# Last layer-0 chunk reordered on TensorE, VectorE and ScalarE; one inverse root for tiles 8 to 15, turned side by side in two PSUM banks

## The edit

No arithmetic is added or dropped except one inverse root. The parts:

- DVE: the inverse root and statistics of tiles 8 to 11 leave the last chunk; one `inverse_root(slice(8, 16))` stands where that of 12 to 15 was. The end of the chunk is put in another order, and `onto_stream(NC - 2)` moves behind `remote_out(NC - 1, 0)`. Of the rows of `xn` DVE now makes four tiles (10, 11, 14, 15) in place of two.
- PE: `turn(46)` goes ahead of `remote(6)`, `weigh(46)` ahead of `project(6)`; the logits of tiles 0 to 7, `turn_x1(2)`, and the logits of tiles 8 to 11 go later; four `keep_warm` products are dropped; `turn_x1(3)` writes bank 7, right behind `turn_x1(2)` in bank 6, and `keys_values(4)` comes behind the logits.
- ACT: `evacuate_xT(1, 1)` goes behind the last exponents, `keys_values(0)` to `(3)` go ahead of all of `normalise1(2)` and `(3)`.
- SP: the store of tiles 8 to 11 of `xn` waits for DVE's half too.

```diff
@@ ACT
-                act.copy(xnT[:, b, WIN + o:WIN + o + 512], bank[6 if layer else i % 2][:]).then_inc(s_xTs, 1)
+                act.copy(xnT[:, b, WIN + o:WIN + o + 512], bank[(6 + i // 3) if layer else i % 2][:]).then_inc(s_xTs, 1)
...
-                act.wait_ge(s_rstd, (2, 2, 3, 4)[i])
+                act.wait_ge(s_rstd, (2, 2, 3, 3)[i])
...
-                if n == NC - 1:
-                    evacuate_xT(1, 1)
...
-            normalise1(2, range(8, 12))
-            keys_values(0)
+            evacuate_xT(1, 1)
             remote(NC - 1)
-            keys_values(1)
+            for g in range(4):
+                keys_values(g)
+            normalise1(2, range(8, 10))
+            normalise1(3, range(12, 14))
             evacuate_xT(1, 2)
-            keys_values(2)
-            normalise1(3, (13, 15))
             evacuate_xT(1, 3)
...
-            keys_values(3)
             keys_values(4)
@@ PE, in the last chunk
                 weigh(g + 2)
+                if not more:
+                    turn(g + 4)
                 if n:
                     remote(n - 1)
...
-                if n == NC - 1:
-                    pe.wait_ge(s_xTs, 5)
-                    turn_x1(1)
-                turn(g + 4)
...
                 weigh(g + 3)
                 turn(g + 5)
-                if n:
+                if n and more:
                     project(n - 1)
                 if not more:
-                    pe.wait_ge(s_xTs, 6)
-                    logits(1, "Wgate", range(0, 8), M0).then_inc(s_lg, 1)
+                    pe.wait_ge(s_xTs, 5)
+                    turn_x1(1)
                 weigh(g + 4)
@@ PE, behind the chunks
+            project(NC - 2)
+            weigh(NU - 1)
             pe.wait_ge(s_sub, NU)
             pe.wait_ge(s_parts, 8)
             keys_values(0)
-            weigh(NU - 1)
+            pe.wait_ge(s_x1, NC - 1)
+            turn_remote(NC - 1)
+            pe.wait_ge(s_xTs, 6)
+            logits(1, "Wgate", range(0, 8), M0).then_inc(s_lg, 1)
+            remote(NC - 1)
             keys_values(1)
-            keep_warm(3, 4)
-            pe.wait_ge(s_lgread, 2)
-            turn_remote(NC - 1)
-            keep_warm(3, 2)
-            pe.wait_ge(s_x1, NC - 1)
-            remote(NC - 1)
             sum_kv(0)
             project(NC - 1)
-            turn_x1(2)
             keys_values(2)
             sum_kv(1)
-            logits(1, "Wgate", range(8, 12), bank[5])
             keys_values(3)
             sum_kv(2)
-            pe.wait_ge(s_xn, 5)
+            keep_warm(3, 2)
+            pe.wait_ge(s_lgread, 2)
+            turn_x1(2)
+            pe.wait_ge(s_x1, NC)
             turn_x1(3)
+            logits(1, "Wgate", range(8, 12), bank[5])
+            logits(1, "Wgate", range(12, 16), bank[5][:, 4 * E:]).then_inc(s_lg, 1)
             keys_values(4)
-            logits(1, "Wgate", range(12, 16), bank[5][:, 4 * E:]).then_inc(s_lg, 1)
             sum_kv(3)
@@ DVE, in the last chunk
-                if n == NC - 1:
-                    dve.wait_ge(s_x1, NC - 2)
-                    statistics(range(8, 12))
-                    spread(slice(8, 12))
...
-                if n:
+                if n and more:
                     onto_stream(n - 1)
@@ DVE, behind the chunks
+            local_sums(NC - 1)
+            local_heads(NC - 1)
             remote_out(NC - 1, 0)
+            onto_stream(NC - 2)
+            remote_out(NC - 1, 1)
+            local_turned(NC - 1)
+            near_part(NC - 1)
+            dve.wait_ge(s_x1, NC - 2)
+            statistics(range(8, 12))
             dve.wait_ge(s_lg, 2)
             read_logits(first, bank[6])
-            local_sums(NC - 1)
-            remote_out(NC - 1, 1)
-            local_heads(NC - 1)
-            local_turned(NC - 1)
-            near_part(NC - 1)
             mixed(NC - 1)
             dve.wait_ge(s_x1, NC - 1)
             statistics(range(12, 14))
+            aggregate(range(8, 14))
             onto_stream(NC - 1)
             dve.wait_ge(s_x1, NC)
             statistics(range(14, 16))
-            spread(slice(12, 16))
-            for t in (12, 14):
-                last = dve.tensor_scalar(xn[:, t, :], x[:, t, :], mv[:, t, 0:1], rstd[:, t:t + 1], ALU.subtract, ALU.mult)
-            last.then_inc(s_xn, 1)
+            aggregate(range(14, 16))
+            own.wait()
+            inverse_root(slice(8, 16))
+            for i in (2, 3):
+                for t in (4 * i + 2, 4 * i + 3):
+                    last = dve.tensor_scalar(xn[:, t, :], x[:, t, :], mv[:, t, 0:1], rstd[:, t:t + 1], ALU.subtract, ALU.mult)
+                last.then_inc(s_xn, 1)
```

20 lines of the change are left out of this document (13 added, 7 removed).

## What the kernel has to compute

```python
xn = _layernorm(x)
x = x + _L0_attn_ref(xn, ...) + _L0_ffn_ref(xn, ...)
xn = _layernorm(x)                        # the seam
x = x + _L1_attn_ref(xn, ...) + _L1_ffn_ref(xn, ...)
# L1 attention: k = elu(xn @ Wk + bk) + 1; v = xn @ Wv + bv; kv = k.T @ v summed over all tokens
# L1 experts: gout = xn @ Wgate + bgate; topv, topi = top_k(gout, 2); every token goes to two experts
```

## Baseline

| | |
|---|---|
| Median of 3 runs | 373.73 us (372.53 to 373.87) |
| Profiled execution | 372.24 us, its span 370.4 us |
| Busy share of the span | PE 86%, DVE 63%, ACT 49%, POOL 41% |
| Granted clock of TensorE, mean | 0.967 |
| The seam, from the last chunk's last scores to the first gather of layer 1 | about 169 to 210 us of the span |
| Expert tiles of layer 1 | from about 214 us on |

### Its profile

The page is one execution under the profiler, slowest core; times in us unless marked ns, Lnnn a source line. Parts: engine busy times, 40 slices in busy tenths (PEclk is TensorE's granted clock), DMA queues, the critical chain, the costliest instruction groups (busy, mean ns, idle before and its releaser), DMA issues.

```text
span 370.4 us, 11512 instructions
## 1 busy us (share of the span) xinstructions
PE 318.9 (86%) x4024; PEld 276.5 (75%) x4024; DVE 233.0 (63%) x722; ACT 180.0 (49%) x517; POOL 152.1 (41%) x203
## 2 busy tenths in 40 slices
PE   0867899999999899896878979999999999999800
PEld 0556677878998778675655569999999999999800
DVE  4758878782115699997588868875664444444416
ACT  1536466466556665646358633333334444444304
POOL 9130774010001787430122264545458875543320
PEclk9999999999999999999899699999999999999975
DMA  7990114002651101012011368788788888997046
GB/s 222 354 317 10 45 45 135 13 2 73 178 159 30 51 23 45 4 58 87 32 58 56 127 213 275 249 235 260 229 264 272 295 277 280 295 282 250 26 128 226
DMA packets 36664, 57.23 MB, mean 155 GB/s; under 512 B 4320, under 2 KB 15904, under 8 KB 36608
## 3 DMA queue, kind: packets, MB, share of 16 engines
q1 hardware_dynamic: 31840, 46.14, 40.2%
q0 software_dynamic: 4192, 9.31, 7.7%
q10 hardware_dynamic: 576, 1.05, 0.9%
HBM read 46.59 MB, written 9.90 MB: 152 GB/s over the span
## 4 chain that ended last, share of the span: by engine, by line
PE 69%; DVE 14%; issue 6%; ACT 5%; DMA 4%; POOL 1%; SPq 1%; ACTq 0%; DVEq 0%; POOLq 0%
PE bank L1297 19%; PE bank L1279 9%; PE bank L1306 4%; PE bank L1085 4%; PE bank L1071 4%; PE bank L1005 3%; PE bank L978 3%; DVE rmax L1501 3%; PE bank L858 2%; DVE shared L1505 2%; DMA cb<-in_cb 2%; PE bank L1028 2%; PE bank L1252 1%; PE bank L925 1%; PE bank L905 1%
## 5 line engine op out<-in xcount | busy, mean ns | idle before, releaser
L1297 PE MATMUL bank<-kf,shared 128*128 128x128 f32 x624 | 76.1, 275 | 0.0
L1297 PEld LDWEIGHTS bank<-kf,shared 128*128 128x128 f32 x624 | 73.3, 192 | 0.4
L543 POOL DMA_INDIRECT y_rows<-rows,to x39 | 39.0, 999 | 49.7 <-DVE rows L1755 48.3
L832 ACT ACTIVATE we<-bank,bcol 128x128 f32<-128x128 f32 x78 | 24.4, 363 | 53.6 <-PE bank L1297 53.6
L1747 DVE SCALAR_TENSOR_TENSOR we<-bank,bcol,we 128x128 f32<-128x128 f32 x78 | 23.7, 346 | 40.2 <-ACT we L832 40.1
L537 POOL DMA_INDIRECT rows<-xn_rows,from x39 | 37.6, 965 | 19.1 <-issue 11.3
L1279 PE MATMUL bank<-xtT,shared 128*128 128x128 f32 x312 | 41.4, 276 | 0.9 <-ACT xtT L800 0.7
L1279 PEld LDWEIGHTS bank<-xtT,shared 128*128 128x128 f32 x312 | 38.0, 192 | 1.5 <-ACT xtT L800 0.9
L1501 DVE TENSOR_REDUCE rmax<-bank 128x8 f32<-128x512 f32 (+2 forms) x48 | 30.1, 628 | 13.3 <-PE bank L978 10.4
L817 ACT ACTIVATE kexp<-bank,bcol 128x128 f32<-128x128 f32 x78 | 24.4, 363 | 29.0 <-PE bank L1279 29.0
L1726 DVE SCALAR_TENSOR_TENSOR kf<-bank,bcol,kexp 128x128 f32<-128x128 f32 x78 | 23.9, 347 | 20.6 <-ACT kexp L817 19.6
(11 more groups left out here) (249 smaller groups left out, 643.2 us busy)
## 6 DMA issues: line engine op xcount, KB each, us to landing
shared<-in_w1s SPq DMA_DIRECT2D x39, 512.0 KB, 4.7
shared<-in_w1s SPq DMA_DIRECT2D x39, 256.0 KB, 4.2
we<-in_we SPq DMA_DIRECT2D x8, 514.0 KB, 3.6
xn_rows<-xn SPq DMA_DIRECT2D x8, 256.0 KB, 2.3
x<-in_x SPq DMA_DIRECT2D x4, 256.0 KB, 3.5
xs_rows<-kf POOLq DMA_DIRECT2D x4, 256.0 KB, 7.7
y_rows<-kf POOLq DMA_DIRECT2D x4, 256.0 KB, 10.4
w1s<-in_w1s SPq DMA_DIRECT2D x2, 512.0 KB, 15.0
```

What stands on the lines that cost most here:

```text
L543: pool.indirect_dma_start(out=y1_rows, in_=ysb[:, i % 4, :], in_offset=None, out_offset=bass.IndirectOffsetOnAxis(ap=to1[:, i:i + 1].bitca ...
L832: last = act.activation(sil2[:, (k - 1) % 2, a, :], bank[(1, 3)[(k - 1) % 2]][:, P * a:P * a + P], ACT.Silu, bias=bias(e, 4 + a))
L1297: mm = pe.matmul(bank[(1, 3)[(k - 1) % 2]][:, P * f:P * f + P], wglb[:, (k - 1) % 4, a, P * f:P * f + P], zT2[:, (k - 1) % 2, a, :], start ...
```

## A guess before measuring

DVE's chain ahead of `best` was taken as the bound: 2.55 + 4.8 - 0.52 - 0.5 = 6.3 us, less 0.2 behind it, 6.1. That takes the median from 373.73 to 367.6 us, range 365.8 to 369.9.

## On the chip

Faster: a run takes 1.4% less time than it did.

The changed kernel takes 368.36 us (median of four: 371.44, 368.42, 368.30, 365.71) against 373.64 for the kernel before on the same chip (372.53 to 373.87): ratio 0.9862, 95% interval 0.9815 to 0.9909. Forecast were 367.6 us, range 365.8 to 369.9. The profiled execution is the slowest of the four (371.44) and is left out of the ratio. It was timed in two more batches, unaltered: 369.32 against 372.31 (0.9908, 0.9871 to 0.9945) and 369.28 against 373.59 (0.9894, 0.9847 to 0.9941). So the gain is between 3.0 and 5.3 us, by the batch; the three intervals overlap, so the batches don't contradict each other.

What follows compares the result with a forecast made beforehand.

Steps and rivals of the forecast that it cites:

- 1, the root: DVE's separate inverse root of tiles 8 to 11 goes: gain 2.55 us, the wider remaining root costing nothing.
- 2, the waits: DVE's four waits from 172.86 to 185.11 us, 5.1 in all: gain 4.8 us, bounds 2.5 and 5.1.
- 3, two more rows of `xn` on DVE: Two more rows of `xn` on DVE, ahead of `best`, cost 0.52 us, hidden by nothing.
- 4, POOL's adds: POOL's adds beside DVE's root and `mix`: one meeting more, costing 0.5 us, bounds -0.5 and 1.0.
- 5, the second logits: PE's second logits are done at 184.7, DVE's search over tiles 0 to 7 at 185.1: cover 0.4 us, no cost.
- 6, the prefix sums: PE's work ahead of the prefix sums is done at 189.2, DVE's count at 190.1: cover 0.9 us.
- Behind `best`: POOL's adds of pairs 4 to 7 meet DVE's two-operand steps in other places: 0.2 us off the gain.
- Rival B: PE's clock falls elsewhere, from about 180.7 us: 1.2 to 1.6 us lost, 368.8 to 369.2 us; chance 0.17.
- Rival C: DVE's waits for `project` and the remote half's product come back: 2.3 us lost, 369.9 us; chance 0.12.
- D: Slower than before: ACT's `keys_values(3)`, ahead of the norm, delays rows and logits; 375.7 us at 10 us lateness; chance 0.04.
- E: DVE's chain doesn't set the end; first expert tiles wait for weights or stored rows: 373 us; chance 0.05.

Runs made afterwards that it cites:

- b2: The kernel before, unaltered, timed against itself and profiled a third time: 373.51 us against 372.96, ratio 1.0019.
- a1: The changed kernel unaltered, timed and profiled again: 369.32 us; its repetition, a1_third, 369.28 us.
- a3: The changed kernel with the inverse root of tiles 8 to 11 back ahead of `mix` of chunk 6: 371.04 us, ratio 0.9949 to the kernel before.
- a4: The changed kernel with POOL's adds for key pairs 2 and 3 cut to one column, leaving work out: 367.02 us, ratio 0.983 to the kernel before.
- v1: The changed kernel with key pairs 0 to 3 summed by accumulated PE products without POOL's adds: 367.81 us, ratio 0.9846 to the kernel before.
- k1: The changed kernel with both turns of tiles 8 to 15 in one PSUM bank: 371.39 us, one execution.
- a2: The changed kernel with seven idle PE products in place of two ahead of the turns (the warm version): 367.51 us; repeated, 366.87 us.
- d1: The changed kernel with DVE adding chunk 6's product and doing the first remote half ahead of chunk 7's local part: 367.01 us, one execution.
- v2: The changed kernel with all POOL key adds moved to PE, ACT's fourth pair later, prefix sums earlier, two idle products dropped: 364.61 us, ratio 0.9782.

## Review

### Why the prediction was right, and where its sum was off

All distances but the first row are behind the end of the last shift.

| | before | before, b2 | forecast | change, first | change, a1 |
|---|---|---|---|---|---|
| last shift starts, from the span's start | 168.39 | 168.87 | as before | 170.43 | 169.89 |
| `mix` of chunk 6 | 3.86 | 3.87 | under 0.3 | 0.15 | 0.15 |
| `mix` of chunk 7 | 12.57 | 11.16 | - | 5.43 | 5.43 |
| root ends | 18.97 | 17.58 | 12.2 | 12.31 | 12.30 |
| `best` starts | 19.64 | 18.24 | 13.3 | 13.49 | 13.48 |
| first gather | 40.96 | 39.58 | 34.8 | 36.98 | 34.35 |
| gather to the last expert product | 142.24 | 142.27 | - | 143.10 | 144.63 |
| half clock in the seam | 175.0 to 178.4 | none | none | 184.8 to 191.7 | none up to 200.3 |

*1, the root.* 2.55 forecast. Putting it back (a3) costs 3.2 us at `best`, 2.55 and 0.6 of waits. That eight tiles are no dearer than four held as well: 2.46 us where no POOL add is near (a4).

*2, the waits.* From shift to root DVE stands still for 0.42 us, near the 0.3 forecast, so 4.7 of the 5.1 in the earlier trace rows are gone; taken were 4.8. The order alone removes most of them (a3, with the root back, still waits only for 1.0). The forecast read the rows as four waits; the third, 1.2 us in the earlier trace rows, is two, of 0.8 and 0.4, which leaves the sum as it is. With the other terms as measured that is 2.55 + 4.7 - 0.51 - 0.46 = 6.3 us; found at `best` are 6.15. But here lies the size that was off. 5.1 us is what that one execution of before had, and b2, at the full clock through its seam, has 3.6. From b2 the sum is 2.55 + 3.2 - 0.51 - 0.46 = 4.8, and 4.76 is measured (18.24 to 13.48). So the term is 4.7 against an execution that loses its clock at 175 and 3.2 against one that doesn't, and I had priced the first as if it were every one.

*3, two more rows of `xn` on DVE, 0.52.* No run tells their price apart. In a1 `best` follows the root's end by 1.18 us, and before by 0.67: 0.51 more, as taken.

*4, POOL's adds.* Forecast was one meeting more at 0.5; two in the root cost 0.92 together (a4), so 0.46 for one more. The forecast's other figure, all of the add's 0.72 for a meeting, is too high: the two steps started 0.06 and 0.19 us into their adds in the first profile, ended with them, and paid 0.51 and 0.41; a step that starts with the add would pay 0.55 (0.72 less its own 0.17).

*5, the second logits.* The cover of 0.4 us held at full clock (a1, no wait). It was passed in v1, where ACT was 1.1 us late, and in the change's first execution, where the clock was low: 0.39 us. Two banks save PE 0.72 us of standing still (k1).

*6, the prefix sums.* At full clock they are in time: PE waits 0.42 us for DVE's count, not DVE for PE:

```profile
191.71 0.23 PE L895 MATMUL bank<-chosen_bf,cb 128*128 128x128 bf16 x1 [0.42 <-DVEq L1671]
```

The cover was not the 0.9 of the forecast, because PE is ready later than forecast (20.8 against 20.2 us behind the shift).

Behind `best` I had reckoned with 0.2 lost; the stretch to the gather is 20.87 us in a1 and 21.34 in b2, so 0.47 was gained instead: 5.2 us at the gather. That is not a steady gain. It hangs on which of DVE's steps meet POOL's adds: a2's repetition has 21.39 at full clock, with one such meeting more.

*Rival B* is real and was undersized. The lower level stood in the seam in the change's first profile, in a3 and in k1. In the first it begins at 184.8, 0.4 us behind an idle gap of PE of 1.5 us, and costs 2.6 us at the gather (36.98 against 34.35); forecast was 1.2 to 1.6. PE's own lateness was forecast well: its prefix sums start at 23.17 in place of 20.79, where a1 was ready for them, 2.4 us, for which I had 0.8 + 1.7 = 2.5. The cover was not: it is 0.42 us (the row above) in place of 0.4 + 0.9, which gives 2.0, and 1.93 is measured. The other 0.70 are the two POOL adds met behind the prefix sums (a1), for which I had nothing. With the idle gap cut to 0.44 us (a2) two profiles show no half clock there, and the medians are 1.8 and 2.4 us lower.

*Rival C* did not come: DVE waits 0.20 us for the product and not at all for `project`, in place of 2.6. *D* did not decide anything in the change: ACT's fourth pair is done 0.9 us ahead of the root's end, not 1.5. But its mechanism is half of what stopped v1. *E* fell: a gather that comes earlier ends the kernel earlier, though not by all of it, and where only POOL's adds were made short (a4) `best` and gather moved together, by 0.92 and 0.93 us.

*What is given back.* The forecast's sum ended at the gather. Behind it the expert loop takes 0.7 to 1.0 us longer than before in the profiles of the change and its variants without a half clock in the first expert tiles (143.1 for the change, 143.0 for a2, 143.2 for d1, against 142.24, 142.15 and 142.27 for before; only a3, with the root back, has 142.63), and 2.4 us longer where the lower level falls there (a1 from 213.9 to 217.4, a1_third; the window from 213.1 to 216.5 is above, 0.62). The third expert tile then starts 9.0 us behind the first's product, against 7.2 and 7.4 where it does not. The 0.9 us come up in steps, 0.1 to 0.3 us each at the first, fourth, eighth and twelfth expert tile and 0.2 at the last; between the thirteenth tile and the last but one both kernels keep the same pace. Of the 0.9 us part stands at DVE's scaled rows: the profile's waits of PE from 205 us on name them for 1.9 us in the change and 1.5 in b2 (in all, times, longest):

```profile
PE bank L1253 <- DVE we L1710: 1.9, 2, 1.7
```

Its cause is open. That the earlier gather meets other transfers is argued only; no run tells it.

*The balance.* 5.2 us at the full clock, less 0.9 in the loop, is 4.3. Of this the change loses 2.6 in one profile of three (seam) and 1.5 in two (the loop), 1.9 on the average; the kernel before loses 1.4 in two of three, 0.9 on the average. 4.3 - 1.9 + 0.9 = 3.3 us, where the three batches gave 5.3, 3.0 and 4.3. Not in this is what stands ahead of the seam: the last shift starts at 170.1 on the average of the change's three profiles and at 168.4 of before's, 1.7 us later, so that the profiled spans differ by only 1.7 us (368.3 to 370.0). Whether that 1.7 is the change's or chance is open (b2). With three profiles each this shows the order of magnitude, no more.

The forecast of 6.1 counted the old seam's 1.4 in full, and nothing for the loop or the clock elsewhere. The mechanism came as forecast; that the first batch lay only 0.8 us from the number is partly luck, since the gain of the two others is 3.0 and 4.3 us.

### What to carry to other kernels

When an engine's waits in a chain are to be removed, ask first which of them the clock made in that one execution: profile the kernel before twice, at the place of the change, ahead of pricing them. A step that the waiting engine does ahead of what others wait for costs more than its length: here 2.55 us of root brought 0.6 of waits, and putting the other engines' steps under DVE's work took away another 2.6 us of waits by itself (a3 waits 1.0 us, b2 3.6). Count also what stands ahead of the change and behind it: of 6.15 us at `best` the times showed 3.0 to 5.3. And where POOL's elementwise work can be folded into an accumulation on PE, the few steps of DVE beside it come back too, but only if the engine that fed POOL is not then the one that is late.

### What the runs showed of the hardware

A small DVE instruction with two SBUF inputs that lasts 0.17 us lasted 0.58 and 0.68 us beside a POOL add of 0.72 us; without two such adds the root of thirteen steps took 2.46 us in place of 3.38. The two long steps end with their adds, to 0.03 us, so a meeting cost what was left of the add less the step's own time, 0.46 on the average and not the whole 0.72.

The granted clock of TensorE fell to 0.50 over stretches of 3.4 to 6.9 us, and for one and the same program at different places: for the change from 41.5 and 184.8 us in one profile and from 213.9 and 214.0 in two, for the kernel before from 175.0 in two of three and from 39.9 in the third. One more stretch, that starts between 200 and 209 us, is in every profile of both. An idle gap of 1.50 us that ended at 183.87 (a1) had the full clock behind it, one of the same length in the change's first profile (ending at 184.42) had 0.50 from 184.8 on, and one in k1 (ending at 185.31) from 188.0 on; the window of k1 has most of that stretch in it:

```profile
183.87 1.40 PE L883 MATMUL bank<-cf,xn 128*128 128x128 f32 x8 [1.50 <-ACT xn L593]
```

```profile
187.00:190.40 3.40, 3.09 (x72) 2.46 (x71) 2.55 (x12) 0.59 (x1) 0.00 (x0) 0.64 0.55 204
```

What decides between them is not settled here. Single executions of one program differ by some 4 us (370.4 to 374.4 for the kernel before in one batch), which is as much as the change brings; so the verdict on v2 rests on six executions and an interval clear of the change's, and for the warm version there is none.
